# Regrouped first attention, its end laid over the first experts, and gates by max and match_replace

## The diff under test

In phase 0 the slots are regrouped: a tile's probabilities are turned two slots on from its scores instead of one, values and output projection both come three slots on, and the causal mask is laid into the score banks at the end of the slot before, as an fp32r product. The three slots behind the last group are put between the first three experts of phase 1. Weight splits before phase 1 go from six to four, the quantisation of the next layer's weights is cut in four parts, and the mean square of `qc` in four (`qm`). The gate picks its best experts by `max` and `match_replace` instead of pairwise comparison, in three stages instead of five. Phases 5 and 7 keep two copies of the turned input and of the gate's coefficients, so the copy of the coefficients and the copy of the phase 5 input are gone, and the split in phase 7 comes earlier.

```diff
@@ -60,17 +60,16 @@
-GATES = {1: 5, 5: 1, 7: 3}
+GATES = {1: 3, 5: 1, 7: 3}
 
 LEAD0 = 2
-FIRST0 = {0: [("w0", 3)], 1: [("wabs",)], 2: [("wsum",)]}
-EARLY = 6
+EARLY = 4
 AHEAD = 8
...
@@ -184,56 +183,60 @@
-def first_attention(part, following, dve, pe):
-
-
-    def slot(e, n):
-
-        order = []
-        if 0 <= e < T0:
-            order += [("sp", e, n), ("s0", 2 * e, n), ("s0", 2 * e + 1, n)]
-        if 0 <= e + LEAD0 < T0:
-            order += [("k0", e + LEAD0, n)]
-        if 0 <= e < T0:
-            order += [("e0", 2 * e, n), ("e0", 2 * e + 1, n)]
-        if 0 <= e + LEAD0 < T0:
-            order += [("q", e + LEAD0, n)]
-        if 0 <= e - 1 < T0:
-            order += [("t", 2 * e - 2, n), ("t", 2 * e - 1, n)]
-        if 0 <= e + 2 < 2 * GB:
-            order += [("v0", (e + 2) % GB, (e + 2) // GB, n)]
-        if 0 <= e - 2 < T0:
-            order += [("av", e - 2, n), ("al", e - 2, n)]
-        if 0 <= e - 3 < T0:
-            order += [("wo", e - 3, n)]
+def head_slot(e, n):
+
+    tile, older, oldest = 0 <= e < T0, 0 <= e - 2 < T0, 0 <= e - 3 < T0
+    order = []
+    if older:
+        order += [("t", 2 * e - 4, n), ("t", 2 * e - 3, n)]
+    if oldest:
+        order += [("av0", e - 3, n), ("al", e - 3, n)]
+    if tile:
+        order += [("sp", e, n), ("s0", 2 * e, n), ("s0", 2 * e + 1, n), ("e0", 2 * e, n), ("e0", 2 * e + 1, n)]
+    if 0 <= e + LEAD0 < T0:
+        order += [("k0", e + LEAD0, n), ("q0", e + LEAD0, n)]
+    if 0 <= e + 2 < 2 * GB:
+        order += [("v0", (e + 2) % GB, (e + 2) // GB, n)]
+    if oldest:
+        order += [("wo0", e - 3, n)]
         if e - 3 == T0 - 1:
             order += [("osum", n)]
-        return order
+    if 0 <= e + 1 < T0:
+        order += [("mk", e + 1, n)]
+    return order
+
+
+RANK0 = {k: n for n, k in enumerate(("t", "av0", "al", "sp", "s0", "e0", "k0", "q0", "v0", "wo0", "osum", "mk"))}
+
+
+def first_attention(part, following, dve, pe):
+
 
     if part == "begin":
-        return slot(-2, 1) + slot(-1, 1)
+        return head_slot(-2, 1) + head_slot(-1, 1)
     ahead = {0: dve[0:1], 1: dve[1:2], 2: dve[2:3], 3: pe[0:2], 4: pe[2:]}
     if following == 0:
         ahead[1] = dve[1:2] + [("c0",)]
         ahead[4] = [("x0",)]
+        if part == "first":
+            ahead[0] = ahead[0] + [("w0", 3)]
+            ahead[1] = ahead[1] + [("wabs",)]
+            ahead[2] = ahead[2] + [("wsum",)]
+            for j in range(4):
+                ahead[3 + j] = ahead.get(3 + j, []) + [("wq", j)]
+            ahead[7] = [("bkm",)]
     else:
-        for t, ks in {6: (0, 1), 7: (2, 3), 8: (4,)}.items():
-            ahead[t] = [("gate", k) for k in ks]
-        ahead[8].append(("ct",))
-        for t, es in {7: (0,), 8: (1, 2), 9: (3, 4), 10: (5,)}.items():
-            ahead[t] = ahead.get(t, []) + [("w", e) for e in es]
+        ahead[4] = pe[2:] + [("split",)]
+        ahead[5] = [("gate", 0), ("gate", 1)]
+        ahead[6] = [("gate", 2), ("ct",), ("w", 0), ("w", 1)]
+        ahead[7] = [("w", 2), ("w", 3)]
     order = []
-    for t in range(T0 + 3 if part == "last" else T0):
-        now = {n: slot(t - T0 * n, n) for n in (-1, 0, 1)
-               if not (part == "first" and n < 0 or part == "last" and n > 0) and (n == 0 or t < T0)}
+    for t in range(T0):
+        now = {n: head_slot(t - T0 * n, n) for n in (-1, 0, 1)
+               if not (part == "first" and n < 0 or part == "last" and n > 0)}
         merged = [e for n in sorted(now) for e in now[n]]
         order += sorted(merged, key=lambda e: RANK0[e[0]]) + ahead.get(t, [])
-        if part == "first":
-            order += FIRST0.get(t, [])
-    return order + ([("split",)] if following == 1 else [])
-
-
-RANK0 = {"sp": 0, "s0": 1, "k0": 2, "e0": 3, "q": 4, "t": 5, "v0": 6, "av": 7, "al": 8, "wo": 9, "osum": 10}
+    return order
...
@@ -246,12 +249,17 @@
+        if part == "first":
+            order = (head_slot(T0, NG - 1) + hidden(0) + head_slot(T0 + 1, NG - 1) + hidden(1)
+                     + head_slot(T0 + 2, NG - 1) + hidden(2))
         for e in range(NE0):
             if part == "first" and EARLY + e < NE0:
                 order.append(("w", EARLY + e))
             order += hidden(e + 3)
-            if e in (5, 6, 8, 9):
-                order.append(("qc", (5, 6, 8, 9).index(e)))
+            if 2 <= e < 2 + GB:
+                order.append(("qm", e - 2))
+            if e in (6, 8, 9):
+                order.append(("qc", (6, 8, 9).index(e) + 1))
             if e in (0, 1, 4):
...
@@ -284,17 +292,18 @@
-    gates, split = gate(following), [("split",)]
+    gates, split = gate(following), [("split",)] * (following != 5)
     if part == "last":
         turn = lg = ln = gates = split = []
     if phase == 5:
-        return ([("coef",), ("u",)] + turn + [("tt",)] + ln[0:2] + lg + ln[2:3] + [("bl", 0), ("bl", 1)] + gates + split)
+        return [("u",)] + turn + [("tt",)] + ln[0:2] + lg + ln[2:3] + [("bl", 0), ("bl", 1)] + gates
     ex = [("exs" if e % 2 else "ex", e, half) for e in range(E3) for half in range(2)]
-    extra = {2: [("gt",)], 1: turn, 3: lg, 4: gates[0:1], 5: gates[1:2], 6: gates[2:3], 8: ln[0:1], 10: ln[1:2], 12: ln[2:3]}
-    order = [("coef",)]
+    extra = {2: [("gt",)], 1: turn, 3: lg, 4: gates[0:1], 5: gates[1:2], 6: gates[2:3], 8: ln[0:1], 9: split, 10: ln[1:2],
+             12: ln[2:3]}
+    order = []
...
@@ -536,23 +545,27 @@
-        xcur = work_q[:, 1024:2048].rearrange("p (k n) -> p k n", k=KT)
-        xhi = rounded["work_q"][:, 1024:2048].rearrange("p (k n) -> p k n", k=KT)
-        xlo = rounded["work_v"][:, 3072:4096].rearrange("p (k n) -> p k n", k=KT)
+        xcur = [z.rearrange("p (k n) -> p k n", k=KT) for z in (work_q[:, 1024:2048], region["prob"][:, 0:1024])]
+
+        xhi, xlo = ([z.rearrange("p (k n) -> p k n", k=KT) for z in homes] for homes in
+                    ((rounded["work_q"][:, 1024:2048], rounded["prob"][:, 0:1024], rounded["ctxT"]),
...
@@ -640,14 +654,13 @@
-        coef = sb("coef", [P, GB, NE0])
+        coefs = sb("coefs", [P, 2, GB, NE0])
...
@@ -905,12 +929,15 @@
                 pool.affine_select(out=m[:, :], in_=m[:, :], compare_op=ALU.not_equal, fill=1.0, base=0,
                                    pattern=[[-1, P]], channel_multiplier=1)
 
-            pool.affine_select(out=causal[:, :, :], in_=causal[:, :, :], compare_op=ALU.is_ge, fill=NEG, base=0,
-                               pattern=[[0, 4], [-1, P]], channel_multiplier=1)
+            pool.affine_select(out=causal[:, :], in_=causal[:, :], compare_op=ALU.is_ge, fill=NEG, base=0,
+                               pattern=[[-1, P]], channel_multiplier=1)
+            pool.drain()
+            pool.tensor_tensor(causal_r[:, :], causal[:, :], ones[:, :], ALU.mult)
+            pool.tensor_tensor(ident_r[:, :], ident[:, :], ones[:, :], ALU.mult)
...
@@ -1126,15 +1148,21 @@
+                    elif stage == "mk":
+
+                        j, n = at
+                        scored = st if n == 0 else step_of(0, st.i + 1)
+                        for e in range(2):
+                            bank = open_d(scored, "s0", 2 * j + e, 0)
+                            pe.matmul(bank[:, :].rearrange("p (b k) -> p b k", b=GB), ident_r[:, :],
+                                      causal_r[:, :].unsqueeze(1).to_broadcast([P, GB, P]), start=True, stop=False,
+                                      skip_group_check=True)
                     elif stage == "sp":
 
                         j, n = at
-                        banks = [open_d(st, "s0", 2 * j + e, n) for e in range(2)]
-                        pe.wait_ge(a_done, made(st, "a", "q", j, n))
+                        banks = [d_bank[st.seg.kd[("s0", 2 * j + e, n)] % st.seg.d_ring] for e in range(2)]
+                        pe.wait_ge(a_done, made(st, "a", "q0", j, n))
                         pe.wait_ge(d_done, made(st, "d", "k0", j, n))
-                        for e in range(2):
-                            pe.matmul(banks[e][:, :], identb[:, :], causal[:, :, :], start=True, stop=False,
-                                      skip_group_check=True)
...
@@ -1290,7 +1319,8 @@
                             pe.wait_ge(w_split, e + 1)
-                        mm = product3(bank[:, :], [((w13_hi[e][:, j, kt, :], w13_lo[:, e, j, kt, :]), (xhi[:, kt, :], xlo[:, kt, :]))
+                            pe.wait_ge(x_split, 1)
+                        mm = product3(bank[:, :], [((w13_hi[e][:, j, kt, :], w13_lo[:, e, j, kt, :]), (xhi[2][:, kt, :], xlo[2][:, kt, :]))
                                                    for kt in range(KT)])
...
@@ -1570,10 +1600,8 @@
-                        if ph in (5, 7):
-                            act.wait_ge(d_full, st.d(*(("bl", 1) if ph == 5 else ("ex", E3 - 2, 1))) + 1)
                         act.wait_ge(a_done, st.a("xt", 1, 1) + 1)
-                        act.activation(xcur if st.following == 5 else xhi, xnT[:, :, :], ACT.Copy).then_inc(x_hi, 1)
```

(46 more changed lines are left out.)

## What the kernel has to compute

```python
def _L0_xattn_ref(keys, queries, values, Wq, Wk, Wv, Wo):
    q = jnp.einsum('bsd,hde->bhse', queries, Wq)
    k = jnp.einsum('bsd,hde->bhse', keys, Wk)
    v = jnp.einsum('bsd,hde->bhse', values, Wv)
    scores = jnp.einsum('bhqe,bhke->bhqk', q, k) / jnp.sqrt(jnp.float32(HD))
    scores = jnp.where(tril, scores, NEG_INF)
    attn = jax.nn.softmax(scores, axis=-1)
    out = jnp.einsum('bhqk,bhke->bhqe', attn, v)
    concat = out.transpose(0, 2, 1, 3).reshape(B, S, H * HD)
    return concat @ Wo

def _L0_ffn_ref(x, gate_w, w1, w2, w3, ws1, ws2, ws3):
    weights, indices = _gate(xt, gate_w)
    c = c.at[jnp.arange(T)[:, None], indices].add(weights)
    h1 = jnp.einsum('td,edi->tei', xt, w1)
    h3 = jnp.einsum('td,edi->tei', xt, w3)
    a = jax.nn.silu(h1) * h3
    y = jnp.einsum('tei,eid,te->td', a, w2, c)
    z = jax.nn.silu(xt @ ws1) * (xt @ ws3) @ ws2
    return (y + z).reshape(shape)

x = x + jnp.tanh(g_xattn[0]) * _L0_xattn_ref(ctx_1024, _layernorm(x, axis=-1), ctx_1024, ...)
x = x + jnp.tanh(g_ffn[0]) * _L0_ffn_ref(_layernorm(x, axis=-1), ...)
...
```

## Where the time went without the edit

| | |
|---|---|
| median of 3 runs | 1476.18 us (1474.66 to 1484.98) |
| profiled execution, its own time | 1485.74 us |
| its span | 1483.6 us |
| TensorE matmul (PE) busy | 1293.6 us, 87% |
| VectorE (DVE) busy | 902.2 us, 61% |
| ScalarE (ACT) busy | 580.2 us, 39% |
| GpSimd (POOL) busy | 473.5 us, 32% |
| mean granted TensorE clock | 0.919 |

### One profiled run, no edit

One profiled execution on the slowest core, in us unless ns is written; L12 is line 12 of the kernel. 1 busy time (PEld: TensorE's weight loads), 2 busy tenths in 40 slices (PEclk: granted clock), 3 DMA queues, 4 the chain that ended last, 5 costly groups with the idle time before them and its releaser, 6 DMA issues.

```text
span 1483.6 us, 28799 instructions
## 1 busy us (share of the span) xinstructions
PE 1293.6 (87%) x11524; PEld 1085.7 (73%) x11554; DVE 902.2 (61%) x2020; ACT 580.2 (39%) x1064; POOL 473.5 (32%) x549
## 2 busy tenths in 40 slices
PE   4899999996988999998877765799988799988997
PEld 3687878875877888887666544578877677767997
DVE  6857575664775665765567667646635455534774
ACT  3344444344343333232565422145532365542332
POOL 0544444336753233244254334111100231110332
PEclk9999999996999999999698758999978999986998
DMA  5010000022112111122300000000000000000000
GB/s 220 1 59 1 15 1 2 1 93 100 58 44 72 58 58 58 59 71 45 135 3 2 1 1 0 1 16 17 16 16 1 0 16 17 16 2 1 15 15 29
DMA packets 20452, 49.48 MB, mean 33 GB/s; under 512 B 4760, under 2 KB 11680, under 8 KB 19040
## 3 DMA queue, kind: packets, MB, share of 16 engines
q1 hardware_dynamic: 20320, 47.64, 9.3%
HBM read 45.40 MB, written 2.23 MB: 32 GB/s over the span
## 4 chain that ended last, share of the span: by engine, by line
PE 56%; DVE 16%; issue 12%; ACT 5%; POOLq 4%; DVEq 3%; POOL 3%; DMA 0%; ACTq 0%
PE d_bank L1018 12%; PE a_bank L1018 9%; PE s_pair L1018 7%; PE t_pair L1185 4%; PE t_pair L1018 3%; POOLq L976 2%; PE s_pair L1177 2%; PE t_pair L1311 2%; PE s_pair L1311 2%; PE a_bank L1231 2%; PE t_pair L1262 2%; DVE xn L1771 2%; DVE work_q L1958 1%; PE s_pair L1262 1%; DVE work_k L1967 1%
## 5 line engine op out<-in xcount | busy, mean ns | idle before, releaser
L1848 DVE TENSOR_REDUCE cmxs<-s_pair 128x8 f32<-128x1024 f32 x96 | 117.1, 1220 | 67.8 <-PE s_pair L1177 66.7
L1185 PE MATMUL t_pair<-work_q,work_k 32*128 32x128 f32 x1536 | 153.3, 318 | 0.0
L1177 PE MATMUL s_pair<-work_k,work_q 32*128 32x256 f32 x768 | 115.7, 421 | 31.5 <-DVE cmxs L1848 15.6
L1185 PEld LDWEIGHTS t_pair<-work_q,work_k 32*128 32x128 f32 x1536 | 128.5, 205 | 2.4
L920 POOL TENSOR_TENSOR prob<-prob,rden 128x512 f32<-128x512 f32 x64 | 66.3, 1057 | 185.4 <-DVE rden L1865 185.4
L891 POOL TENSOR_TENSOR work_k_r<-work_k,work_k_r 128x512 fp32r<-128x512 f32 x56 | 74.0, 1321 | 152.5 <-ACT work_k_r L1581 152.5
L1177 PEld LDWEIGHTS s_pair<-work_k,work_q 32*128 32x128 f32 x768 | 75.3, 200 | 47.2 <-DVE cmxs L1848 23.1
L1512 ACT ACTIVATE prob<-prob 128x512 f32<-128x512 f32 x64 | 40.5, 632 | 139.2 <-DVE prob L1857 139.2
L1581 ACT ACTIVATE work_k_r<-work_k 128x512 fp32r<-128x512 f32 x56 | 35.4, 632 | 145.0 <-DVE work_k L1967 125.9
L1182 PE MATMUL t_pair<-c_hi 12*128 12x128 bf16 x768 | 89.3, 229 | 1.9 <-ACT c_hi L1507 1.8
L870 POOL TENSOR_TENSOR rstds<-nv,minus_half 128x4 f32<-128x4 f32 x30 | 32.6, 1087 | 161.7 <-DVE nv L1755 161.5
(11 more groups left out here) (573 smaller groups left out, 4191.8 us busy)
## 6 DMA issues: line engine op xcount, KB each, us to landing
x_hi<-coef_rows SPq DMA_DIRECT2D x16, 512.0 KB, 3.7
c_hi<-coef_rows SPq DMA_DIRECT2D x16, 512.0 KB, 3.7
ctxT<-in_ctxT SPq DMA_DIRECT2D x10, 512.0 KB, 3.5
w_ffn<-in_w SPq DMA_DIRECT2D x3, 1024.0 KB, 7.0
w_ffn<-in_w SPq DMA_DIRECT2D x1, 2304.0 KB, 9.2
work_v<-in_ctx SPq DMA_DIRECT2D x4, 512.0 KB, 3.9
w_ffn<-in_we SPq DMA_DIRECT2D x1, 2048.0 KB
out<-x SPq DMA_DIRECT2D x4, 512.0 KB, 2.9
```

The source lines that it names most:

```text
L1177: mm_s = pe.matmul(s_pair[:, e, f * 256:(f + 1) * 256].rearrange("p (e k) -> p e k", e=2), qT[strip(r), f, seq], kTm[strip(r), f, :, seq], ...
L1185: mm_t = pe.matmul(t_pair[:, e, m * P:(m + 1) * P], kTm[strip(r), f, m % 2, seq_t], qT[strip(r), f, seq_t], start=False, stop=True)
L1848: dve.tensor_reduce(cmxs[:, j // 2 % 2, 2 * (j % 2):2 * (j % 2) + 2, :], s_pair[:, :, :].rearrange("p e (m k) -> p e m k", m=4), AX.X, ALU.max
```

## Forecast, written ahead of the run

The prediction took TensorE to bound the kernel nearly throughout, with gains where it runs out of work. Its terms, 1 + 15 + 9 + 8 + 3 = 36 us, gave 1440 us, range 1423 to 1462 us.

## Measured

Run time went down by 1.5%.

The changed kernel takes 1456.39 us (median of four runs, 1455.29 to 1457.34), the kernel before, run beside it, 1478.1 us (1474.66 to 1484.98). The ratio is 0.9847, with a 95% interval of 0.9808 to 0.9886: about 21.7 us, 1.5%, faster. The kernel before has two levels of time: of its 20 executions whose clock is on record, 13 took 1474.6 to 1478.7 us at a granted clock of 0.925 to 0.927 and 7 took 1482.9 to 1486.4 us at 0.919 to 0.923, and its profiled one (1485.74 us, 0.919) is of the second kind.

What follows compares the result with a forecast made beforehand.

Steps and rivals of the forecast that it cites:

- The stretch should shrink towards GpSimd's busy time, 15 us less: End of the first attention, 333 to 370 us: last three head slots laid between first three experts, 15 us less.
- The regrouping was put at about 1 us: First attention: moving the transposes one slot back or building the causal mask one slot early gains about 1 us.
- TensorE's slices are 90% busy or more: First attention: TensorE is 90% busy or more at full clock, so reordering there buys little, about 1 us.
- The gate's term: Expert groups: max and match_replace on 16 values replace pairwise comparison; 3 us in each of three groups, 9 us.
- Phase 7 was to give 8 us: Last phase: two input copies remove TensorE's split wait and half clock, 3.1 us three times, of which 8 taken.
- Perhaps 3 us: Spread weight quantisation at the start and the removed copies in phase 5 give perhaps 3 us together.
- The way to the other side: End of first attention: late expert weights stall ScalarE, GpSimd and TensorE behind the split; kernel ends at 1482 us.

## Looking back

### Why the forecast held the time and missed most of its terms

The forecast was 36 us faster, 1440 us, with 1423 to 1462 us as the range. The kernel takes 1456.4 us against 1478.1 us, 21.7 us faster: inside the range, at its slow end, with terms of which the largest had the wrong sign. That the time fell within the range was luck in good part: the errors of the terms went both ways.

**The main cause of the measured gain** is the short gate of the first feed-forward layer. With pairwise comparison put back alone, the kernel took 1475.8 us instead of 1456.4 us: 19.4 us. TensorE's waits for the gate's coefficients bear it out: 14.2 us in the kernel before, 3.3 us in the changed one, 14.2 us with the comparison back. The other 8.5 of the 19.4 us belong to the comparison in the new list, and it is open whether the kernel before paid them. The second is the double buffer of phase 5: undone alone it cost 8.0 us, of which 4.2 us lie where the copy stood in the kernel before. Against them stands the regrouping of the first attention, together with the overlapped end: with the old order in the slots and everything else changed, the kernel took 1449.8 us, 6.6 us less. These three make 19.4 + 8.0 - 6.6 = 20.8 us, near the 21.7 us measured, but they were undone one at a time, each in the changed kernel, and how they act together was not measured. The nearness is no proof of the split.

**"The stretch should shrink towards GpSimd's busy time, 15 us less" is the step that failed.** The forecast put the last head slots between the first experts and expected the end of the attention to shrink by 15 us. From the third output sum of the attention to the first sum of experts the kernel before took 165.5 us, the changed one 171.7 us, 6.3 us longer, of which 1.9 us are work that moved into the stretch. The forecast took an engine's busy time for what bounds the stretch and did not follow the new list of stages to see which stage waits behind which. There the output projection came to stand directly behind the values product of its own tile, and TensorE waited 4.88, 3.97 and 3.77 us for two copies and a subtraction. With only that projection moved behind the expert's two products the kernel took 1443.7 us, 12.7 us less. With six instead of four weights split ahead as well it took 1437.8 us: in the changed kernel GpSimd finishes an expert's split at 369.52 us and TensorE starts that expert at 369.62 us. GpSimd's busy time in the stretch is nearly the same in both, 83.97 and 83.21 us, and the stretch took 171.7 and 151.7 us, so the sum was not the bound: what counted was what GpSimd did first. The forecast counted the four weights split early, instead of six, as less work ahead; in truth it shortened the lead from which the experts' loop lives. With both edits the stretch is 13.8 us shorter than in the kernel before, close to the 15 us of the forecast, so the gain was there to be had, by an order that the change did not have. The overlap by itself cost 1.8 us (1454.6 us with the three slots apart), which is inside the spread of the runs.

**The regrouping was put at about 1 us; it was 11.8 us in the first three groups.** With the old order the third output sum came at 288.7 us instead of 276.9 us; 1.9 us of this are work that only moved behind the sum, and 6.0 us fall in the first group. "TensorE's slices are 90% busy or more" was true, but 1.2 us of idle time in each group of 76.8 us and a chain at the boundary that runs over normalising, softmax and ScalarE's copy still hide under such a slice, and TensorE was busy another 1.2 us longer in it; the changed group of 74.5 us has no idle time of TensorE at all. In the overlapped end the same order cost more than that. There a tile's values and its projection share a slot without other work between them. The two effects are the same edit, and a forecast has to price it at both places. The third group of the attention, from output sum to output sum, before and after:

```profile
core 0: us, PE busy (x) PEld busy (x) DVE busy (x) ACT busy (x) POOL busy (x), PEclk, DMA share, GB/s
213.63:290.45 76.82, 75.66 (x576) 61.36 (x584) 49.01 (x98) 32.53 (x59) 29.76 (x27) 1.00 0.01 1
```

```profile
202.43:276.89 74.46, 74.46 (x585) 63.80 (x584) 47.99 (x98) 33.29 (x59) 30.10 (x27) 1.00 0.01 1
```

**The gate's term had the right mechanism and the wrong size.** 9 us were forecast, in three groups of experts. Between the traces the second and third groups got 2.6 and 4.0 us shorter, and with comparison put back alone they were 4.0 us longer each. The larger part of what that cost, 11.1 us, lies in the stretch of the attention's end and the first expert group, where the comparison of 7.2 us (316.20 to 323.40 us) stands ahead of the coefficients' transpose, and with it ahead of the rest. The forecast had that stretch under another heading and put GpSimd in front of it.

**Phase 7 was to give 8 us and gave none;** it is 1.0 us longer. The split of 1.58 us that TensorE waited for at the start of the second and third group is gone, but the wait is not: 1.60 and 1.59 us before, 1.86 and 1.85 us after. At the start of the fourth group TensorE waited in the kernel before already for the last addition and not for the split, 2.27 us, and waits 2.46 us now; the forecast had counted the split there too. The chain of waits of the changed kernel at the start of the second group:

```profile
1355.06 3.10 DVE xn L1811 x3
1358.16 0.80 DVE x L2156 x2
...
1359.09 2.90 PE d_bank L1042 x12
```

Ahead of the split stood VectorE's normalising of the next input and the addition into `x`, which frees the bank that TensorE needs. They end the wait now, and the twelve matmuls behind it are at half clock as before, 2.90 against 2.93 us. The normalising took 2.00 us before at such a boundary and takes 3.10 us now. Beside it run two additions of GpSimd (1354.85 to 1356.27 us and 1356.43 to 1357.69 us) where one ran before; whether they are what stretched it was not tried.

**"Perhaps 3 us" for the start and phase 5** was too little. Phase 5 alone is 8.0 us by the run that undid it: 4.2 us in phases 4 and 5, for the copy that it waited for stood in the chain at three boundaries, and most of the rest at the start of phase 6, which took 43.3 us at a granted clock of 0.92 in that run and 40.3 us at 1.00 in both kernels. The first output sum came at 134.0 us instead of 136.8 us with the old slots, the cut quantisation and the mask laid ahead, 2.8 us; the last two were not told apart.

**The way to the other side** was that expert weights land late and engines of fixed order stand at their split. No wait that the profile names in the stretch ends with a transfer, so nothing shows the weights landing late. But GpSimd did stand at the split: 3.8 us of it, for two experts, ran ahead of the subtraction for which TensorE waited 4.88 us. The forecast expected this to eat the whole gain; the stretch grew by 6.3 us, and the rest paid for it.

The ratio of one trace to another also misleads here: the two profiled spans differ by 28.0 us, the medians by 21.7 us, and the 7.8 us of phases 4 and 5 at a granted clock of 0.76 against 0.88 did not come back when phase 5 was undone. The 2.5 us of phase 6 are of the same kind: its last 191 matmuls took 32.9 us in the kernel before and 29.9 us in the changed one, but 32.3 us again in the two runs with the projection moved, whose phase 6 is that of the changed kernel.

### What to carry to other kernels

When stages are interleaved in fixed order on every engine, go through the new list and ask for each stage of the busiest engine what stands between it and the stage that makes its input; an order that is right with six other products in the slot is wrong in the slots at the end, where they are missing. The busy time of a second engine bounds nothing by itself: GpSimd did the same 83 us of work in 171.7 us and in 151.7 us, and what differed was the place of the projection and GpSimd's lead over TensorE. When a wait is removed, look at what the same engine would have waited for next: in phase 5 there was nothing else behind the copy, in phase 7 TensorE came to wait for an addition instead of the split, and only the first brought time. And undo a part in the new list with care: it prices the part among its new neighbours, which is not always what the old kernel paid.

### What the runs showed of the hardware

VectorE's MAX8 on 16 values takes about 0.10 us (0.41 us for four), and MATCH_VALUE_LOAD with MATCH_REPLACE8 0.09 and 0.16 us; an instruction on 1024 values of the comparison takes 1.22 us at its best. The whole choice of the best four of 16 for four sequences went from 7.2 to 1.3 us. The Trainium skill, page "VectorE: DVE Perf Modes", section "First, the fixed hardware budget", says that the pipe has eight slices and that the maximum of eight uses eight comparators, one per slice. The trace shows the one instruction and its time, not the slices.

A small instruction of VectorE can be held up by a large one of GpSimd. Two timelines of the changed kernel, VectorE's and GpSimd's:

```profile
425.80 1.29 DVE L1725 TENSOR_TENSOR cmq<-cmq,tri 128x64 f32<-128x64 f32 x1
```

```profile
425.72 1.28 POOL L915 TENSOR_TENSOR work_k_r<-work_k,work_k_r 128x512 fp32r<-128x512 f32 x1 [3.54 <-ACT work_k_r L1609]
```

The same instruction of VectorE took 0.23 us where GpSimd was idle (at 308.74 us); here, and in the two groups after, it takes 1.29 us. At the place shown it ends at 427.09 us, 0.09 us behind the end of GpSimd's. The Trainium skill, page "SBUF — State Buffer", section "Who interferes with whom", says that an instruction of VectorE with two inputs in SBUF contends with one of GpSimd that reads SBUF, and these numbers agree with it.
